# Cross-attention kernel, eight batches on one core: constants loaded inside the first batch's rounds, ScalarE issuing part of its stack, maxima of group 1 beside exponentials of group 0, and a fused last norm

## The chip, the core and the metric

One core of a Trainium2 chip. The metric is device time in microseconds (us). TensorE is PE, VectorE DVE, ScalarE ACT, GpSimd POOL, SyncE SP.

## The reference

For each of 8 batches of 512 rows and 256 columns:

```
q, k, v = x@Wq + bq, ctx@Wk + bk, ctx@Wv + bv      # 16 heads of 16
scores  = q k^T / 4, allowed where j < i           # strictly causal
ctx'    = softmax(scores) v                        # row 0 set to 0
y       = layer_norm(x + ctx'@Wo + bo, g1, b1n)
out     = layer_norm(y + relu(y@W1 + b1)@W2 + b2, g2, b2n)   # 1024 hidden
```

## The kernel before

All products outside attention are fp32, done as three matmuls of a high part and a low part. A weight or an input is loaded raw, ACT copies its high part, and DVE or POOL subtracts to get the low part. Q and K are split in three bf16 parts (`qk_part`: ACT writes hi, DVE the `rest`, ACT mid, POOL the last part). The parts are put on top of one another in `qk_stack` by DMAs of 64 KB, 12 per group of 4 heads, so that one bf16 matmul over 96 rows gives a score.

The work of a batch is 4 rounds, one per group, of 10 slots. In a slot PE makes a transposed score tile (`scores_for_exp`, tile `scores_T`) and ACT takes its exponential into `probs`. Beside it runs a unit `n` (`scores_for_maxima`: PE fills `scores`, DVE reduces it in `reduce_maxima` to `maxima`). After the ten units of a group PE transposes the maxima (`mT`), ACT and DVE write their negative as two bf16 parts in `shift`, and two 4 KB DMAs (`load_shift`) put them into `qk_stack` as two more rows. Only then can the group's exponentials begin. POOL masks the diagonal (`keep`), PE multiplies with V (`pv13`, `pv2`, `pv0`).

Tables (`FIRST`, `MAIN`, `NEXT`, `LAST`, `END`) say for every round and slot what each engine does; each engine executes its own list in that order. Pass -1 is the prologue, pass 0 holds the exponentials of batch 0 and the Q and K of batch 1, passes 1 to 7 also the output side of the batch before. In pass -1 the maxima of groups 0 and 1 are reduced (20 units), and each later round does 10 units, two groups ahead of its exponentials.

SP issues every DMA from one queue in a written order. In the prologue that is: inputs and weights, then ten constants (three columns, seven rows broadcast to 128 partitions), then the stack of groups 0 (12 loads), the inputs of batch 1, the stack of groups 1 and 2 (24), and the shift of group 0. In pass 0 the stack of group 3 and, once Q and K of batch 1 are there, the stacks of batch 1 follow, with the shifts between them. `probs` holds raw weights at first, and `v_aug` raw W2, so ACT waits for all low parts of the weights ahead of the first exponential.

After batch 7's last product each row tile t of `z` is normalized (`stat2`, `mv2`, POOL's `root2`, `xhat2`) and scaled by g2 and b2n: tiles 0 and 1 by POOL, tiles 2 and 3 together by DVE at the very end, with a store of two tiles behind each.

Of the kernel before, what the change touches and what calls it, by code (L numbers as in the profile page):

```python
# [56 lines left out]

FIRST = {
    "TENSOR": [
# [8 lines left out]
    ],  # L68
    "SCALAR": [
# [4 lines left out]
    ],  # L74
    "VECTOR": [
        {
         0: ["mv2 1", "n0", "n1", "mv2 2", "xhat2 1", "stat2 2", "z2", "xhat2 2", "z3", "mv2 3", "n2", "V0", "V1", "n3", "n4", "n5", "mT", "n6", "xhat2 3", "n7", "stat2 3", "oT", "K0", "n8", "n9", "Q0"]},
        {
         0: ["AT0", "stat1 0", "n0", "K1", "aW0", "stat1 1", "mT", "n1", "Q1", "n2", "xhat1 0", "mv1 0", "n3", "AT1", "mv1 1", "n4", "n5", "oT", "n6", "xhat1 1", "n7", "n8", "aW1", "n9"]},
        {  # L80
         0: ["yT0", "yT1", "n0", "n1", "h0", "n2", "n3", "n4", "oT", "mT", "n5", "n6", "h1", "h2", "h3", "n7", "h4", "n8", "n9"]},
        {
         0: ["z0", "n0", "stat2 0", "h5", "n1", "z1", "n2", "mv2 0", "mT", "n3", "h6", "h7", "n4", "n5", "n6", "oT", "xhat2 0", "n7", "stat2 1", "n8", "n9"]},
    ],
    "POOL": [
        {
# [114 lines left out]
         0: ["z0", "z1", "stat2 0", "mv2 0", "xhat2 0", "stat2 1", "mv2 1", "z2", "xhat2 1", "stat2 2", "mv2 2", "z3", "stat2 3", "mv2 3", "xhat2 2", "xhat2 3"]},  # L201
# [5 lines left out]
        {0: ["root2 0", "root2 1", "out 0", "root2 2"], 1: ["out 1"], 6: ["root2 3"]},  # L207
# [6 lines left out]
WARM_UP = 12  # L214
# [16 lines left out]

# [11 lines left out]

def batch_of(r, step):
# [36 lines left out]
def bass_xattn(nc, x_T_in, c_T_in, x, Wq, bq, Wk, bk, Wv, bv, Wo, bo, ln1_g, ln1_b, W1, b1, W2, b2, ln2_g, ln2_b, out):  # L281
# [8 lines left out]
    with ExitStack() as stack:  # L290
# [72 lines left out]
        const_loaded = sem("const_loaded")  # L363
        bias_loaded = sem("bias_loaded")
# [718 lines left out]
```

## Time and profile before

| | us |
|---|---|
| median of 3 runs | 621.98 (621.7 to 623.51) |
| profiled execution, its own time | 623.92 |
| its span, first to last instruction | 622.2 |
| PE busy | 568.1 (91%) |
| DVE busy | 457.4 (74%) |
| ACT busy | 363.5 (58%) |
| POOL busy | 324.9 (52%) |

The profiled execution took 1.72 us more than its span, and 1.94 us more than the median of the runs.

### The profile page before, as it was taken

Reading aid. Unit: us, or ns where it says so; the run is one execution under the profiler, and the core shown is the slowest. Engines: PE = TensorE matmul, PEld = TensorE weight load, DVE = VectorE, ACT = ScalarE, POOL = GpSimd, SP = SyncE. Lnnn points to the kernel's source line nnn. Section 1 sums busy time; section 2 is a strip of 40 time slices with the busy share of each in tenths; the row PEclk is TensorE's granted clock in tenths of the full one; section 3 lists DMA queues with packets and bytes.
Section 4 is the critical chain, followed back from the end, with each engine's and each line's share of the span. In section 5 each row is a group of like instructions: output and inputs, shape, how many; then the busy total and the mean of one; then the engine's idle time right before and its main releaser. Section 6 shows DMA issues by size and latency. Waiting matters only on the chain.

```text
span 622.2 us, 12291 instructions
## 1 busy us (share of the span) xinstructions
PE 568.1 (91%) x4076; PEld 384.1 (62%) x4076; DVE 457.4 (74%) x1607; ACT 363.5 (58%) x647; POOL 324.9 (52%) x441
## 2 busy tenths in 40 slices
PE   6279979999999999999999999999999999899795
PEld 3116425747775677647765677657765686566675
DVE  2396878886789777986789767977788769833845
ACT  3505746777366854778366844777376834584260
POOL 6643425652494635851494546851494515444753
PEclk8758979999999999999999999999999999989998
DMA  7673474263316513273316413263316312100001
GB/s 264 136 150 53 81 138 82 42 138 52 53 36 140 99 25 82 37 169 51 53 41 166 77 30 67 48 158 52 54 45 118 61 31 58 58 13 1 19 17 35
DMA packets 39007, 47.10 MB, mean 76 GB/s; under 512 B 11168, under 2 KB 22304, under 8 KB 38944
## 3 DMA queue, kind: packets, MB, share of 16 engines
q1 hardware_dynamic: 38944, 46.31, 35.5%
q8 instruction: 33, 0.54, 0.4%
q14 instruction: 30, 0.25, 0.1%
HBM read 16.65 MB, written 4.19 MB: 34 GB/s over the span
## 4 chain that ended last, share of the span: by engine, by line
PE 60%; DVE 19%; SPq 8%; issue 6%; ACT 3%; DMA 2%; POOL 1%; ACTq 0%; POOLq 0%; DVEq 0%
PE scratch L912 36%; PE o_ps L970 7%; PE scores_T L953 7%; SPq L439 7%; PE scores L934 7%; DVE scores L768 6%; PE scratch L977 2%; DVE stat L786 2%; ACT x_T_hi L705 2%; DVE maxima L768 1%; DVE y L800 1%; DVE x_T_lo L822 1%; DVE hid_lo L864 1%; DMA probs<-in_L_xattn_Wq_dram 1%; DVE rest L836 1%
## 5 line engine op out<-in xcount | busy, mean ns | idle before, releaser
L768 DVE CUSTOM_DVE_ANT_0 scores<-scores,mask 128x384 f32<-128x384 f32 (+3 forms) x512 | 239.5, 513 | 61.9 <-PE scores L934 60.5
L666 ACT ACTIVATE probs<-scores_T 128x512 f32<-128x512 f32 x320 | 181.1, 597 | 117.6 <-PE scores_T L953 114.0
L548 POOL TENSOR_SCALAR_AFFINE_SELECT probs<-probs 128x512 f32<-128x512 f32 x128 | 80.7, 642 | 186.1 <-ACT probs L666 186.1
L934 PE MATMUL scores<-qk_stack 96*128 96x384 bf16 (+3 forms) x512 | 124.2, 315 | 17.7 <-DMA qk_stack<-qk_part 11.6
L953 PE MATMUL scores_T<-qk_stack 98*128 98x384 bf16 (+3 forms) x512 | 119.2, 306 | 6.3 <-DMA qk_stack<-shift 4.9
L934 PEld LDWEIGHTS scores<-qk_stack 96*128 96x128 bf16 x512 | 40.1, 99 | 76.8 <-DVE maxima L768 32.7
L970 PE MATMUL o_ps<-probs,v_aug 128*32 128x512 f32 (+3 forms) x1024 | 85.4, 442 | 0.0
L912 PE MATMUL scratch<-w_hi,hid_hi 128*128 128x256 f32 x256 | 75.3, 294 | 1.4 <-ACT hid_hi L705 1.4
L953 PEld LDWEIGHTS scores_T<-qk_stack 98*128 98x128 bf16 x512 | 41.5, 99 | 52.0 <-issue 21.2
L912 PE MATMUL scratch<-w_lo,hid_hi 128*128 128x256 f32 x256 | 72.4, 283 | 0.0
L912 PE MATMUL scratch<-w_hi,hid_lo 128*128 128x256 f32 x256 | 72.2, 282 | 0.0
L768 DVE DVE_READ_ACCUMULATOR2_ANT maxima<- 128x1 f32 x512 | 71.7, 140 | 0.0
L822 DVE TENSOR_TENSOR hid_lo<-whole,hid_hi 128x512 fp32r<-128x512 f32 x64 | 48.5, 766 | 26.3 <-ACT hid_hi L705 26.2
L567 POOL TENSOR_TENSOR rstd<-ve,minus_half 128x1 f32<-128x1 f32 (+1 forms) x49 | 29.9, 612 | 70.4 <-DVE ve L795 70.4
L912 PE MATMUL scratch<-x_T_hi,w_hi 128*128 128x512 f32 x128 | 59.2, 463 | 6.4 <-DVE x_T_lo L822 6.2
L704 ACT ACTIVATE whole<-scratch,b_col 128x512 f32<-128x512 f32 x64 | 44.2, 690 | 20.8 <-PE scratch L912 17.1
L912 PE MATMUL scratch<-x_T_lo,w_hi 128*128 128x512 f32 x128 | 51.1, 399 | 0.0
L912 PE MATMUL scratch<-x_T_hi,w_lo 128*128 128x512 f32 x128 | 51.1, 399 | 0.0
L912 PEld LDWEIGHTS scratch<-w_hi,hid_hi 128*128 128x128 f32 x256 | 48.9, 191 | 3.5 <-ACT hid_hi L705 1.8
L912 PEld LDWEIGHTS scratch<-w_lo,hid_hi 128*128 128x128 f32 x256 | 49.0, 191 | 0.2
L912 PEld LDWEIGHTS scratch<-w_hi,hid_lo 128*128 128x128 f32 x256 | 48.9, 191 | 0.0
L970 PEld LDWEIGHTS o_ps<-probs,v_aug 128*32 128x32 f32 x1024 | 24.7, 109 | 32.1 <-issue 28.9
(120 smaller groups left out, 1055.8 us busy)
## 6 DMA issues: line engine op xcount, KB each, us to landing
qk_stack<-qk_part SPq DMA_DIRECT2D x384, 64.0 KB, 2.4
c_in<-in_ctx_T_dram SPq DMA_DIRECT2D x8, 512.0 KB, 5.6
x_in<-in_x_T_dram SPq DMA_DIRECT2D x8, 512.0 KB, 4.4
out_dram<-z SPq DMA_DIRECT2D x16, 256.0 KB, 4.1
y<-in_x_dram SPq DMA_DIRECT2D x7, 512.0 KB, 3.6
probs<-in_L_xattn_W_dram SPq DMA_DIRECT2D x1, 1024.0 KB, 9.2
v_aug<-in_L_xattn_W_dram SPq DMA_DIRECT2D x1, 1024.0 KB, 11.0
qk_stack<-shift SPq DMA_DIRECT2D x64, 4.0 KB, 1.7
```

The source lines that it names most:

```text
L439: queue.dma_start(qk_stack[DK * i:DK * (i + 1), :, g, 2 * e:2 * e + 2, :].rearrange("p a h n -> p a (h n)"), qk_part[rows, pq:pk + 4:pk + ...
L548: nc.gpsimd.affine_select(out=part, in_=part, compare_op=ALU.is_gt, fill=0.0, base=0, pattern=[[0, GH], [1, P]], channel_multiplier=-1).th ...
L567: nc.gpsimd.tensor_tensor(rstd[:, lo:hi], ve[:, lo:hi], minus_half[:, 0:hi - lo], ALU.pow).then_inc(done, 1)
L666: nc.scalar.activation(dst, bank, ACT.Exp, scale=SCALE).then_inc(exp_done, 1)
L704: nc.scalar.activation(whole[:, j % 2, :], src, **how)
L705: nc.scalar.activation(dst[:, k, :], src, **how).then_inc(scr_free[bank], 1)
L768: last = nc.vector.tensor_tensor_reduce(bank[:, at:at + w], bank[:, at:at + w], earlier, 1.0, LOWEST, ALU.add, ALU.max, top[:, h, qt:qt + 1])
L822: nc.vector.tensor_tensor(lo[:, k, :], whole[:, j % 2, :], hi[:, k, :].bitcast(fp32), ALU.subtract).then_inc(whole_lo, 1)
L912: last = nc.tensor.matmul(dst, lhs[a][k], rhs[b][k], start=(k == 0 and i == 0), stop=(k == chunks - 1 and i == 2))
L934: last = nc.tensor.matmul(bank[:, at:at + w], q_stack[0:STACK, g, h, P * qt:P * qt + P], k_stack[0:STACK, g, h, 0:w], start=True, stop=True)
L953: last = nc.tensor.matmul(bank[:, at:at + S - P * kt], k_stack[0:SHIFTED, r, h, P * kt:P * kt + P], q_stack[0:SHIFTED, r, h, P * kt:S], st ...
L970: last = nc.tensor.matmul(o_ps[32 * j:32 * j + 32, P * kt:S], v_aug[:, kt, head, :], probs[:, j, SEG[kt]:SEG[kt] + S - P * kt], start=(kt ...
```

## The change

The diff cut to its core:

```diff
+FILL = { ... }                 # plan of the prologue, of its own
+    "TENSOR": [{1: ["K0"], 3: ["K1"], 6: ["Q0"], 8: ["Q1"]}, {}, {},
+        {0: ["n0", "n1", "n2", "n3", "n4", "n5"], 1: ["n6", "n7"], 2: ["n8"], 4: ["n9"], 5: ["n10"],
+         7: ["mT", "n11", "n12"], 9: ["n13"]}],
 FIRST = { "TENSOR": [
-        {0: ["n0"], 1: ["n1", "V0"], 2: ["z2", "n2"], 3: ["V1", "pv13", "mT", "pv2", "n3", "oT"], ...
+        {0: ["n0", "n1", "V0", "n2", "n3"], 2: ["V1", "n4", "n5"], 4: ["n6"], 5: ["mT", "n7", "n8", "pv0", "n9"],
+         6: ["n10", "n11"], 9: ["n12"]},
...
-WARM_UP = 12
+WARM_UP = 14
-        raw_2 = v_aug[:]...
+        raw_2 = [y[:], z[:]]
-        WEIGHTS_BY_DVE = 4
+        WEIGHTS_BY_DVE = 2
...
-            sp.dma_start(c_in[:], c_cols[0]).then_inc(c_loaded, 16)
+            sp.dma_start(c_in[:, 0, :], c_cols[0][:, 0, :]).then_inc(c_first[0], 16)
             load_weight(0, Wk)
+            sp.dma_start(c_in[:, 1, :], c_cols[0][:, 1, :]).then_inc(c_first[1], 16)
+            load_weight(1, Wq)
             sp.dma_start(x_in[:], x_cols[0]).then_inc(x_loaded, 16)
-            load_weight(1, Wq)
...
+            def load_constants(r):
+                if r == 0:
+                    load_row(bo_row[:], bo, rows_loaded)
+                    load_row(b1n_row, ln1_b, rows_loaded)
+                elif r == 1:
+                    load_row(b2_row[:], b2, rows_loaded)
+                    load_row(g1_row[:], ln1_g, rows_loaded)
+                elif r == 2:
+                    load_columns(g1_col, ln1_g)
+                    load_columns(b1n_col, ln1_b)
+                else:
+                    load_row(g2_row[:], ln2_g, last_rows_loaded)
+                    load_row(b2n_row[:], ln2_b, last_rows_loaded)
+                    load_columns(b1_col, b1)
...
             def load_stack(b, g):
+                halves = range(1) if (b, g) == (0, 0) else range(2)
...
                     if rep == -1 and r == 1:           # ACT
+                        act.wait_ge(qk_hi, 4)
+                        act.wait_ge(qk_mid, 4)
+                        for i in range(6):
+                            if i == 4:
+                                act.wait_ge(qk_lo, 4)
+                            load_product(nc.scalar, 0, 1, i)
...
+                            elif name == "shift":      # ACT, groups 0 and 1 of batch 0
+                                wait_released(act, it, rep, r, "mT")
+                                load_shift(nc.scalar, (r + 1) % GROUPS, (r + 1) % 2)
...
+                    if kind == "mv2" and b == BATCHES - 1:
+                        nc.vector.scalar_tensor_tensor(z[:, i, :], z[:, i, :], mv[:, i, 0:1], g2_row[:], ALU.subtract,
+                                                       ALU.mult).then_inc(z_scaled, 1)
+                elif kind == "xhat2" and b == BATCHES - 1:
...
+                    nc.vector.scalar_tensor_tensor(z[:, i, :], z[:, i, :], rstd[:, i:i + 1], b2n_row[:], ALU.mult,
+                                                   ALU.add).then_inc(z_ready, 1)
```

Further: the low parts of Wv, Wo and W1 are made by POOL in 12 pieces of 128x256 in the prologue (Wv and Wo were DVE's), those of W2 in 8 pieces (`ff`) inside pass 0. The units no longer belong to a round: each round takes the next ones, 14 in the prologue, then 13, 12, 11 and 10 in pass 0, so that the lead of two groups is back at its end. In pass 0 K and Q of batch 1 all stand in round 1. POOL clears `v_aug` at the very start, and `qk_stack`'s rows of ones after Q and K. The last batch is stored in four stores.

What SP issues after the weights, in the program before (`probs`, `v_aug` are raw weights; L439 is a stack load):

```order
L484 DMA g_col<-in_L_xattn_ln_g_dram 128x2x1
L484 DMA b1n_col<-in_L_xattn_ln_b_dram 128x2x1
L484 DMA b_col<-in_L_xattn_b_dram 128x8x1
L487 DMA bv_row<-in_L_xattn_bv_dram 128x256
L487 DMA bo_row<-in_L_xattn_bo_dram 128x256
L487 DMA g_row<-in_L_xattn_ln_g_dram 128x256
L487 DMA z<-in_L_xattn_ln_b_dram 128x256
L487 DMA b_row<-in_L_xattn_b_dram 128x256
L487 DMA g_row<-in_L_xattn_ln_g_dram 128x256
L487 DMA b2n_row<-in_L_xattn_ln_b_dram 128x256
L439 DMA qk_stack<-qk_part 16x2x1024 x12
```

The same place and what follows to the second round of pass 0, in the changed program (L472 is a stack load, L478 a shift):

```order
L510 DMA z<-in_L_xattn_W_dram 128x4x256
L472 DMA qk_stack<-qk_part 16x2x1024 x6
L524 DMA bv_row<-in_L_xattn_bv_dram 128x256
L472 DMA qk_stack<-qk_part 16x2x1024 x12
L487 DMA x_in<-in_x_T_dram 128x2x512
L488 DMA c_in<-in_ctx_T_dram 128x2x512
L472 DMA qk_stack<-qk_part 16x2x1024 x24
L524 DMA bo_row<-in_L_xattn_bo_dram 128x256
L524 DMA whole<-in_L_xattn_ln_b_dram 128x256
L478 DMA qk_stack<-shift 1x16x128 x2
L472 DMA qk_stack<-qk_part 16x2x1024 x12
```

Nine constants have moved behind the stacks, six of the twelve loads of group 0 have left the queue, and so have the shifts of groups 0 and 1.

ACT around its first exponential, in the changed program (in the program before it issued no DMA, and `shift` waited for the constants and all low parts):

```order
L806 ACTIVATE qk_part<-rest 128x512 [waits scr_free0]
L472 DMA qk_stack<-qk_part 16x2x1024 [waits qk_mid,qk_hi]
L472 DMA qk_stack<-qk_part 16x2x1024 x3
L472 DMA qk_stack<-qk_part 16x2x1024 [waits qk_lo]
L472 DMA qk_stack<-qk_part 16x2x1024
L740 ACTIVATE wv_hi<-probs 128x512 [waits weight_loaded2]
L740 ACTIVATE wo_hi<-probs 128x512 [waits weight_loaded3]
L740 ACTIVATE w_hi<-probs 128x2048 [waits weight_loaded4]
L772 ACTIVATE shift<-scratch 16x128 [waits scr_full1]
L478 DMA qk_stack<-shift 1x16x128 [waits scr_free1]
L761 ACTIVATE probs<-scores_T 128x512 [waits st_full,ff_weight_lo,vo_lo]
L747 ACTIVATE x_T_hi<-x_in 128x1024 [waits x_loaded]
```

The two halves of W2's high part and the second shift load stand between these rows too, and are left out here.

## Rows read from the trace of the kernel before

**Rows 1.** Busy time by stage: window, its us, engines, PEclk, DMA share, GB/s

```profile
9.18:20.08 10.90, 8.87 (x24) 6.26 (x24) 4.17 (x5) 6.00 (x9) 6.18 (x4) 0.69 0.85 268
...
34.00:44.00 10.00, 7.78 (x24) 1.65 (x23) 9.93 (x45) 1.21 (x2) 4.11 (x7) 0.50 0.75 121
...
47.00:62.20 15.20, 14.79 (x83) 10.20 (x84) 9.92 (x38) 8.44 (x16) 4.98 (x8) 0.88 0.32 54
62.20:74.00 11.80, 10.76 (x83) 4.78 (x85) 9.79 (x34) 9.25 (x19) 6.91 (x9) 1.00 0.32 52
74.00:86.00 12.00, 8.10 (x69) 3.48 (x61) 9.16 (x42) 6.14 (x12) 2.98 (x5) 0.95 0.79 172
86.00:98.20 12.20, 12.16 (x87) 5.08 (x88) 8.98 (x36) 7.71 (x14) 2.58 (x5) 0.77 0.42 68
...
167.00:236.40 69.40, 67.95 (x511) 47.23 (x510) 55.82 (x202) 44.48 (x82) 38.88 (x54) 1.00 0.38 77
```

**Rows 2.** The chain of waits up to pass 1: start, us, what

```profile
45.18 1.69 DMA qk_stack<-shift
...
84.19 1.70 DMA qk_stack<-shift
...
106.07 3.70 DMA y<-in_x_dram
```

**Rows 3.** Timeline of SP's queue: start, time of the issues together, what

```profile
6.79 4.05 SPq L484 DMA_DIRECT2D g_col<-in_L_xattn_ln_g_dram  x1
...
15.88 0.43 SPq L487 DMA_DIRECT2D bo_row<-in_L_xattn_bo_dram  x1
...
20.08 7.83 SPq L439 DMA_DIRECT2D qk_stack<-qk_part  x12
...
44.55 1.22 SPq L467 DMA_DIRECT2D qk_stack<-shift  x2
...
65.98 8.67 SPq L439 DMA_DIRECT2D qk_stack<-qk_part  x12
```

**Rows 4.** Timeline of the prologue, all engines

```profile
9.19 3.51 POOL L637 MEMSET qk_stack<- 32x4096 f32 x1
9.24 0.63 ACT L648 ACTIVATE wq_hi<-probs 128x512 fp32r<-128x512 f32 x1 [2.96 <-DMA probs<-in_L_xattn_Wq_dram]
...
9.52 0.44 PE L912 MATMUL scratch<-c_T_lo,wk_hi 128*128 128x512 f32 x1
...
9.76 0.63 PE L912 MATMUL scratch<-c_T_hi,wk_lo 128*128 128x512 f32 x1
...
10.18 0.63 PE L912 MATMUL scratch<-c_T_hi,wk_hi 128*128 128x512 f32 x1
...
19.39 0.67 ACT L686 ACTIVATE qk_part<-scratch,bq_col 128x512 bf16<-128x512 f32 x1
...
20.14 0.75 DVE L836 SCALAR_TENSOR_TENSOR rest<-scratch,bq_col,qk_part 128x512 f32<-128x512 f32 x1 [1.33 <-ACT qk_part L686]
20.93 0.63 ACT L711 ACTIVATE qk_part<-rest 128x512 bf16<-128x512 f32 x1 [0.87 <-DVE rest L836]
...
21.64 1.16 POOL L562 TENSOR_TENSOR qk_part<-rest,qk_part 128x512 bf16<-128x512 f32 x1 [0.80 <-ACT qk_part L711]
...
38.06 0.14 DVE L768 DVE_READ_ACCUMULATOR2_ANT maxima<- 128x1 f32 x1
...
40.48 2.77 POOL L555 TENSOR_TENSOR x_T_lo<-x_in,x_T_hi 128x256 fp32r<-128x256 f32 x4 [5.77 <-ACT x_T_hi L652]
```

**Rows 5.** Timeline of the last us, DVE and POOL

```profile
616.49 1.07 POOL L567 TENSOR_TENSOR rstd<-ve,minus_half 128x1 f32<-128x1 f32 x2
...
617.08 0.93 DVE L800 TENSOR_SCALAR z<-z,mv,rstd 128x256 f32<-128x256 f32 x2 [0.25 <-POOL rstd L567]
618.12 0.69 DVE L807 TENSOR_TENSOR z<-z,g_row 128x512 f32<-128x512 f32 x1
618.92 0.69 DVE L810 TENSOR_TENSOR z<-z,b2n_row 128x512 f32<-128x512 f32 x1
```

More of the change, by code:

```diff
@@ L45 @@
 PV_ORDER = (0, 1, 3, 2)
+FILL = {
+    "TENSOR": [
+        {1: ["K0"], 3: ["K1"], 6: ["Q0"], 8: ["Q1"]},
+        {},
+        {},
+        {0: ["n0", "n1", "n2", "n3", "n4", "n5"], 1: ["n6", "n7"], 2: ["n8"], 4: ["n9"], 5: ["n10"],
+         7: ["mT", "n11", "n12"], 9: ["n13"]},
+    ],
+    "SCALAR": [
+        {0: ["K0", "K1", "mid K0", "Q0", "mid K1", "Q1", "mid Q0", "mid Q1"]},
+        {},
+        {},
+        {0: ["mT", "shift"]},
+    ],
+    "VECTOR": [
+        {0: ["K0", "K1", "Q0", "Q1"]},
+        {},
+        {},
+        {0: ["n0", "n1", "n2", "n3", "n4", "n5", "n6", "n7", "n8", "n9", "n10", "mT", "n11", "n12", "n13"]},
+    ],
+    "POOL": [
+        {0: ["last K0", "last K1", "last Q0", "last Q1"]},
+        {},
+        {},
+        {},
+    ],
+}
 FIRST = {
     "TENSOR": [
[8 rows of a table removed]
[8 rows of a table added]
     ],
     "SCALAR": [
[4 rows of a table removed]
+        {0: ["hi x"], 1: ["hi c"], 3: ["mT"], 4: ["shift"]},
+        {0: ["K0", "mid K0", "Q0", "K1", "mT", "mid Q0", "mid K1", "Q1", "mid Q1", "o"]},
+        {0: ["o"], 1: ["mT"]},
+        {0: ["hi x", "mT", "o"]},
     ],
     "VECTOR": [
+        {0: ["n0", "n1", "V0", "n2", "n3", "V1", "n4", "n5", "n6", "mT", "n7", "n8", "n9", "n10", "n11", "n12"]},
         {
[L77 to L83, printed above, removed]
[3 rows of a table added]
     ],
     "POOL": [
-        {
[4 rows of a table removed]
[4 rows of a table added]
     ],
@@ L229, in scratch_order @@
     return [(r, name) for r in range(GROUPS) for s in range(SLOTS) for name in plan(rep)["TENSOR"][r].get(s, [])
-            if name not in PV_TILES and name not in UNITS]
+            if name not in PV_TILES and name not in PER_ROUND]
 def qk_order(rep):
@@ L241, in round_of, with shift_by_scalar @@
     return next(r for r, n in scratch_order(rep) if n == name)
+def shift_by_scalar(rep, r):
+    return any("shift" in names for names in plan(rep)["SCALAR"][r].values())
 def batch_of(r, step):
@@ L441, in load_product, with load_shift @@
                  .then_inc(stack_loaded[g][e], 16)
+        def load_shift(queue, g, parity):
+            for part in range(2):
+                queue.dma_start(q_stack[STACK + part:STACK + part + 1, g, :, :].rearrange("o h (t n) -> o (h t) n", t=QT),
+                                shift[:, parity, part, :]).then_inc(shift_loaded[g], 16)
         block = stack.enter_context(nc.Block())
@@ new lines, in iteration @@
+                        hi, lo = w1_s
+                        pool.wait_ge(weight_hi, 5)
+                        for k in range(KD):
+                            for part in range(FF // D):
+                                cols = slice(D * part, D * part + D)
+                                nc.gpsimd.tensor_tensor(lo[:, k, cols], raw_1[:, k, cols], hi[:, k, cols].bitcast(fp32),
+                                                        ALU.subtract).then_inc(ff_weight_lo, 1)
+            nc.gpsimd.memset(v_aug[:, :, :, DK:2 * DK], 0.0).then_inc(v_cleared, 1)
@@ L753, in split_weights, with reduce_maxima @@
                 nc.vector.tensor_tensor(lo[:], raw, hi[:].bitcast(fp32), ALU.subtract).then_inc(weight_lo, 1)
-            def reduce_maxima(it, r, s):
-                m = 4 * it + r + 2
+            units = itertools.product(range(GROUPS * BATCHES), range(SLOTS))
+            def reduce_maxima(m, s):
                 dve.wait_ge(nat_full, SLOTS * m + s + 1)
-                bank, top = scores[:, s % 2, :], maxima[:, r % 2, :, :]
+                bank, top = scores[:, s % 2, :], maxima[:, m % 2, :, :]
                 if s < 4:
@@ L879, in iteration @@
             def iteration(it, rep):
+                if rep == 2:
+                    dve.wait_ge(last_rows_loaded, 32)
                 for r in range(GROUPS):
```

217 lines of the change are left out of this document (130 added, 87 removed), and 29 rows, old and new, of the table FIRST.

## The prediction

> **What bounds the kernel now.** I read the busy time by stage first. From pass 1 on a batch takes 69.40 us and PE is busy for 67.95 of them [rows 1], so those passes have no room, the change leaves their tables alone, and whatever pass 1 starts earlier the end comes earlier by. The room is ahead of pass 1, before about 98.2 us, and behind the last product. Second, the chain of waits: ahead of pass 0's first exponential it is SP's queue up to the shift of group 0, whose second load lands at 46.87 [rows 2]; in pass 0 it is SP again, up to the shift of group 3 at 84.19 [rows 2]. Third, SP's queue itself: group 0's stack is issued from 20.08, group 0's shift only at 44.55, behind 24 more stack loads, although the last of its maxima was read at 38.20 [rows 3, 4]. The stack of batch 1's group 0 starts at 65.98, when batch 1's Q and K are done [rows 3]. In the stage 74 to 86 PE is busy for 8.10 of 12.00 us, waiting for the shift of group 3, and in the next stage its granted clock averages 0.77 [rows 1].
>
> **The change, by steps, each with the time at which it is done.**
>
> *Q and K of batch 0.* The first four transfers, 1.5 MB, are the same in another order; the last of them let ACT go on at 9.24 [rows 4]. Now x is the last. Its two high halves are half of ACT's 1.05 us each, so x is ready, with two low pieces of 0.69 behind the first half, near 11.4; K0 and K1 need only the halves of ctx and Wk, which at an even rate to 9.24 are in by 5 to 6; with a copy of 0.5 and a low half of 0.7 K0 can begin at about 7.4. Before, PE's first matmuls of K0 start 0.24 us apart (9.52, 9.76), then 0.42 (10.18) [rows 4]: PE had idled since its warm-up and its granted clock fell from the 2.4 to the 1.2 GHz level; it averages 0.69 in that stage [rows 1]. Two more warm-up matmuls join to K0, so I take six matmuls at 0.24 = 1.4 us for a product. Q0 is then done at 12.8 and Q1 at 14.2. Behind it come ACT 0.67, DVE 0.75, ACT 0.63 and POOL 1.16 [rows 4]: hi at 15.0, mid at 16.4, lo at 17.6, against 20.06, 21.56 and 22.80 before. At the 1.2 GHz level a product costs 1.1 more, and Q1 would be some 3 us later: that is the bad end.
>
> *Stack of group 0.* Before, 12 issues of 0.65 from SP [rows 3], and the first maxima at 29.66, since the first loads stood in the DMA engines behind seven broadcast rows. Now SP issues 6 and ACT 6, and only bv's row is left, behind them. Issue alone: from 16.4, five at 0.65, landed some 2.4 later (the shift pair: 44.55 to 46.87), about 21.7 to 22.0. But one queue alone keeps the 16 engines at a 0.75 share in 34 to 44 us [rows 1], one load each 0.65: 12 loads need 12 x 0.65 x 0.75 = 5.9 us of engines whoever issues them, so two queues end at about 15.0 + 5.9 + 2.4 = 23.3. Group 0's first half is wanted first; I take 22.5. What an issue costs on ACT no row shows; the ends are SP's 0.43 (a row) and 4.05 (a column with all the weights ahead of it) [rows 3]. I take 0.65, since it is the same load into a queue as empty. The Trainium skill, DMA: Bandwidth & Descriptors, "Rules for kernel authors", says that spreading DMAs over issuing engines gives no bandwidth and only saves issue time; the trace's 0.75 share agrees. By that rule the second queue saves at most the 3.9 us of issue, and by the engines' share about 2.0 of it.
>
> *Maxima of group 0.* 29.66 to 38.20 is 8.54 us for ten units [rows 4], paced by DVE: 22.5 + 8.5 = 31.0. Group 1's stack follows group 0's on SP and is there at about 30.
>
> *Shift of group 0.* PE, ACT and DVE took about 1.2 together where nothing held them; two issues and the landing 2.3 [rows 2, 3]. No stack stands ahead of it on ACT's queue: 31.0 + 1.2 + 2.4 = 34.6, against 47.0. Cover: ACT's weight copies run from 20.3 to about 25.4. POOL clears the ones (3.51) from 17.6 and makes 12 pieces at 0.69 (2.77 for 4) [rows 4]: 21.1 + 8.3 = 29.4, at a price of 0.8 each 30.7. So the low parts, which the first exponential waits for, have 4 us to spare; beyond that each us is lost one for one.
>
> *Round 0 of pass 0.* It was 15.20 us with DVE busy for 9.92 and PE for 14.79 at clock 0.88 [rows 1]. It loses K0 and Q0 (2 x 1.4 of PE, and the stops of ACT's exponentials behind them) and gets three units more, 0.79 of DVE each. DVE then has 13 x 0.79 + 0.7 + 0.7 + 0.3 = 12.0. Ends: 12.0 and 15.2 + 2.4 = 17.6. I take DVE's 12.0 and 0.7 for its start, as the part removed is where it waited: 47.3.
>
> *Round 1.* Q and K now stand at its head. ACT's list there is one exponential, four copies of 0.67 and three of 0.63, shift 0.3, with DVE's rests between: the last hi about 7.5 us in (ends 6.5 and 9), 54.8. That starts the stack of batch 1 on SP, 65.98 before. The round lasts about 16 (11.80 before, plus what left round 0 and two units): to 63.3.
>
> *SP to the shift of group 3.* Before, 65.98 to 85.9, all issue: 12 + 2 + 12 + 2 and a landing. Two rows stand in it now, 0.43 each [rows 3]: 54.8 + 19.9 + 0.9 = 75.6. Round 2, 11 units, ends near 73, so PE still waits, for 2 to 3 us. Late here: the stack of batch 1's group 1 waits until round 1's scores are issued (62.5), no later than SP comes to it (63.3).
>
> *Round 3 and what stands behind.* 12.20 as before [rows 1]: pass 1 starts at 87.8 against 98.2. Columns and rows of rounds 2 and 3 (0.4 to 0.7 each) go where SP had waited; the shift for pass 1 lands about 86. **Gain ahead of pass 1: 10.3.**
>
> *The last norm.* After the last reciprocal root (616.49 + 1.07 = 617.56) there were two normalizations (0.93), two double tiles of 0.69 and gaps, to 619.61 [rows 5]. Now one fused instruction, about 0.45; the other goes beside POOL's root. Ends at 618.05, **gain 1.5**; the extra store is issued earlier, at no cost.
>
> **Sum.** 622.2 - 10.3 - 1.5 = 610.4 of span. The profiled execution's own time 623.92 becomes 612.1; the median of the runs, 1.94 lower, 610.2.
>
> **Rivals.**
>
> *A, given back in pass 0.* The units and products moved from prologue to rounds 0 and 1 cost what they look like: round 0 at 17.6, batch 1's last hi 9 us in instead of 7.5. For it: DVE is in order and PE waits in its own list for DVE's reading of a unit. Against: DVE was busy for 9.92 of 15.20. 4.9 + 1.5 later, less nothing on SP: 616.6.
>
> *B, more.* PE keeps the high clock and no longer waits for group 3's shift. The two stages 74 to 98.2 hold 3.9 us of idle PE and 0.23 x 12.2 = 2.8 of clock [rows 1]. For it: round 2 has one unit more, and SP comes earlier. Against: SP's chain is as long as before. 610.2 - 5.7 = 604.5.
>
> *C, slower: SP stalls on the constants.* One mechanism: each of the seven to nine small loads now inside pass 0 can hold SP as the first column did, 4.05 us [rows 3], and what waits behind it is the stack of batch 1, then `y`'s load, which is on the chain at 106.07 [rows 2] ahead of POOL's work for pass 1. Seven of the nine stand on the chain; 7 x 3.6 = 25, less 11.8, less 3 that SP had idle: 632. It decides from about 2.1 us a load (14.8 over seven). For it: two of ten loads were that slow. Against: they had more than 4 MB outstanding ahead; the row behind them took 0.43.
>
> *D, the change does not do what it says*: the first exponentials still start near 47, because POOL's pieces or `v_aug`'s wait holds them. POOL's pieces would need 2.1 us each instead of 0.69. Only the tail is left: 620.5, no difference.
>
> **How the numbers follow.** Forecast 0.58, A 0.18, B 0.15, C 0.05, D 0.04. Predicted is 610.2. The low end is B's; the high end is A's, which also covers the 3 us of the cold products and 2 for ACT's issues at up to 1 us. What a measurement can tell from no change is 0.3%, 1.9 us: faster 0.92, same 0.03, slower 0.05.
>
> **What would show it.** Matmuls of K0, K1, Q0, Q1 about 0.24 apart and Q1's hi copy at 15.0; the first maxima at 22.5; the first exponential near 35; SP's stack of batch 1 near 55; group 3's shift landed near 76; pass 1's first exponential near 88; a batch still 69.3 to 69.4; one DVE instruction behind the last root. Wrong would be a first exponential after 40, a round 0 of over 15, or an SP issue of over 2 us between the stacks of pass 0.

## The result: the tail gained what was forecast, the stretch ahead of pass 1 hardly anything

| | before | after |
|---|---|---|
| median of 12 runs each, us | 622.01 (620.8 to 623.79) | 619.13 (618.19 to 623.18) |
| ratio, 95% interval | | 0.9963 [0.995, 0.9975] |
| profiled span, us | 622.2 | 620.3 |
| last matmul, us | 615.39 | 615.39 |

The changed kernel is faster by some 0.4%. The forecast was 610.2 with a range of 604.5 to 616.6: the sign was right, the size was not, and 619.13 lies above the range. In the two profiles the last matmul stands at the same time, so between them the whole difference of span, 1.9 us, is behind it. The profiled execution of the changed kernel took 622.01, which is 2.9 above the median of its runs, where that of before was 1.9 above its own.

Busy time by stage, after (columns as in [rows 1]): the wait for the first exponential, the four rounds of pass 0, and a batch.

```profile
31.80:37.70 5.90, 1.97 (x5) 0.35 (x4) 3.17 (x10) 0.27 (x1) 0.25 (x1) 0.50 0.95 206
38.50:52.90 14.40, 12.24 (x73) 7.68 (x72) 11.20 (x46) 7.67 (x13) 7.04 (x11) 0.84 0.44 79
52.90:69.90 17.00, 15.00 (x101) 7.93 (x103) 12.46 (x49) 11.01 (x21) 8.55 (x11) 1.00 0.27 45
69.90:82.90 13.00, 10.44 (x75) 4.70 (x79) 8.98 (x39) 6.27 (x12) 4.67 (x8) 0.87 0.74 169
82.90:96.70 13.80, 11.24 (x73) 4.23 (x77) 9.41 (x43) 7.21 (x13) 5.75 (x9) 0.79 0.47 78
165.20:234.50 69.30, 67.37 (x508) 46.76 (x503) 55.19 (x199) 44.45 (x80) 38.84 (x54) 1.00 0.37 78
```

The passes behind pass 0 kept their tables. Measured from ACT's first exponential of one pass to that of the next, passes 4 to 6 last 69.3 us in both profiles. Passes 1 to 3 last 65.1, 69.9 and 69.8 in this execution against 64.5, 69.3 and 69.3 before; e3, e4, e5 and e12 below have the same tables there and take 64.6, 69.3 and 69.3. So 1.7 us of this profile belong to this one execution, and what held it is open. Pass 0 has grown from some 49.6 us to 58.2. The next two fences are the chain of waits and the timelines of ACT and SP, after (columns as in [rows 2] and [rows 3]).

```profile
20.99 3.92 DMA qk_stack<-qk_part
...
33.71 3.96 DMA qk_stack<-shift
37.67 0.14 issue
37.80 0.58 PE scores_T L1069
```

```profile
15.56 5.09 SPq L472 DMA_DIRECT2D qk_stack<-qk_part  x6
17.55 4.05 ACTq L472 DMA_DIRECT2D qk_stack<-qk_part  x6
...
29.09 0.45 SPq L487 DMA_DIRECT2D x_in<-in_x_T_dram  x1
29.58 0.48 SPq L488 DMA_DIRECT2D c_in<-in_ctx_T_dram  x1
...
33.10 1.22 ACTq L478 DMA_DIRECT2D qk_stack<-shift  x2
60.12 0.68 ACT L781 ACTIVATE qk_part<-scratch,bq_col 128x512 bf16<-128x512 f32 x1
61.10 8.16 SPq L472 DMA_DIRECT2D qk_stack<-qk_part  x12
...
79.43 1.22 SPq L478 DMA_DIRECT2D qk_stack<-shift  x2
```

The reader is to see three things: ACT issues its last load of group 0's stack from 20.99, and it has landed 3.92 later; the second load of group 0's shift takes 3.96, where that of before took 1.69 [rows 2]; and batch 1's last hi part, at 60.12 to 60.80, ends just ahead of SP's stack at 61.10, which needs it.

The table that the rest of this document goes by is the **lead**: how much earlier than in the profile of before ACT's first exponential of each round starts (before: 47.63, 62.17, 73.75, 86.58, and 97.19 for pass 1). A lead that shrinks from one column to the next was given back in the round between them. The times are read from ACT's timeline.

| lead in us at | round 0 | round 1 | round 2 | round 3 | pass 1 |
|---|---|---|---|---|---|
| forecast | 12.4 | 14.9 | 10.7 | 10.4 | 10.3 |
| after | 9.1 | 9.3 | 3.8 | 3.7 | 0.5 |
| e3, more matmuls in the prologue | 10.4 | 10.9 | 5.4 | 4.0 | 1.5 |
| e4, inputs of batch 1 later | 10.7 | 9.1 | -1.6 | -1.8 | -4.1 |
| e11, constants back in the prologue | 5.7 | 6.2 | 0.7 | 0.3 | -2.9 |
| e12, SP issues all of the stack | 8.0 | 8.7 | 3.2 | 1.8 | -0.7 |
| e5, K0 and Q0 in round 0 | 9.1 | 6.1 | 0.9 | -0.7 | -4.2 |
| e10, same counts, spread out | 9.4 | 9.9 | 1.4 | 0.3 | 0.0 |
| e7, round 3 laid out as before | 8.4 | 9.0 | 3.5 | 3.1 | 3.0 |
| e2, 20 units in the prologue | 8.1 | 8.4 | 8.4 | 6.4 | 5.5 |
| e6, e2 with K and Q in round 1 | 8.6 | 11.5 | 7.5 | 6.3 | 5.9 |
| e8, e2 with group 3's shift on ACT | 8.5 | 8.2 | 8.2 | 11.0 | 8.4 |
| e9, e6 with e8's and e3's edits | 8.3 | 12.5 | 8.6 | 11.4 | 7.9 |

### The profile page after: what moved, and what is told of

It is laid out like the page before. It is cut to its first block, busy times and chain, and to the rows that moved or that the text cites. A ratio compares the mean times of both kernels' runs of the same rounds, so it can differ in the third digit from the quotient of the medians.

```text
span 620.3 us, 12327 instructions
## 1 busy us (share of the span) xinstructions
PE 567.9 (92%) x4078; PEld 383.8 (62%) x4078; DVE 456.3 (74%) x1608; ACT 364.6 (59%) x650; POOL 327.4 (53%) x455
## 4 chain that ended last, share of the span: by engine, by line
PE 61%; DVE 21%; issue 6%; ACT 4%; DMA 3%; POOL 2%; ACTq 1%; SPq 0%; POOLq 0%; DVEq 0%
PE scratch L1027 36%; DVE scores L881 8%; PE o_ps L1086 8%; PE scores_T L1069 8%; PE scores L1050 7%; PE scratch L1093 2%; DVE stat L899 2%; DVE maxima L881 2%; ACT x_T_hi L800 2%; DMA qk_stack<-shift 2%; DVE y L921 1%; DVE hid_lo L976 1%; DMA x_in<-in_x_T_dram 1%; DVE x_T_lo L934 1%; DVE y L981 1%
## 5 line engine op out<-in xcount | busy, mean ns | idle before, releaser
L881 DVE CUSTOM_DVE_ANT_0 scores<-scores,mask 128x384 f32<-128x384 f32 (+3 forms) x512 | 239.1, 513 | 64.5 <-PE scores L1050 63.4
L1050 PE MATMUL scores<-qk_stack 96*128 96x384 bf16 (+3 forms) x512 | 122.5, 314 | 16.4 <-DMA qk_stack<-qk_part 9.1
L1069 PE MATMUL scores_T<-qk_stack 98*128 98x384 bf16 (+3 forms) x512 | 119.6, 308 | 10.3 <-ACT probs L761 5.7
```

The lines of the kernel that those rows point to most:

```text
L881: last = nc.vector.tensor_tensor_reduce(bank[:, at:at + w], bank[:, at:at + w], earlier, 1.0, LOWEST, ALU.add, ALU.max, top[:, h, qt:qt + 1])
L1050: last = nc.tensor.matmul(bank[:, at:at + w], q_stack[0:STACK, g, h, P * qt:P * qt + P], k_stack[0:STACK, g, h, 0:w], start=True, stop=True)
L1069: last = nc.tensor.matmul(bank[:, at:at + S - P * kt], k_stack[0:SHIFTED, r, h, P * kt:P * kt + P], q_stack[0:SHIFTED, r, h, P * kt:S], st ...
```

## The experiments

The ratios are to the kernel before on the same chip. Experiments from different chips are compared by their ratios; 0.001 is 0.62 us. The runs of one kernel lie 1 to 6 us apart, so single steps of the profiles under 1 us carry no verdict. In the profiles with the change's Q and K, the last mid part alone, ahead of all that the experiments change, is done at 16.7 in one and at 17.5 in another.

### The tail alone

The kernel before with the fused last norm, its order of work and its four stores.

```diff
+                    if kind == "mv2" and b == BATCHES - 1:
+                        nc.vector.scalar_tensor_tensor(z[:, i, :], z[:, i, :], mv[:, i, 0:1], g2_row[:], ALU.subtract,
+                                                       ALU.mult).then_inc(z_scaled, 1)
```

> The kernel before with the last norm alone changed: two fused instructions a tile on DVE, the changed END table, four stores. If the tail is worth what its instructions say (two double tiles of 0.69 us and one normalization less behind the last root), 620.5, 1.5 us under the kernel before, and that is more than half of what the whole change brought. If the gain of the change comes from the front instead, 622 with the end no earlier against the last product.

620.94, ratio 0.9969 [0.9952, 0.9986]. From the last matmul to the end of the span it takes 4.9 us (615.63 to 620.5), as after; before it took 6.8 (615.39 to 622.2). DVE and POOL at the end, after (compare [rows 5]):

```profile
616.74 0.47 DVE L911 SCALAR_TENSOR_TENSOR z<-z,mv,g_row 128x256 f32<-128x256 f32 x1
616.90 0.72 POOL L637 TENSOR_TENSOR rstd<-ve,minus_half 128x1 f32<-128x1 f32 x1 [2.15 <-DVE ve L908]
617.66 0.48 DVE L916 SCALAR_TENSOR_TENSOR z<-z,rstd,b2n_row 128x256 f32<-128x256 f32 x1 [0.44 <-POOL rstd L637]
```

One DVE instruction stands behind the last root, which ends at 617.62, and it ends at 618.14. The tail alone gives 0.31 of the 0.37%: what the rest of the change does is within the noise.

### Which part of the opening made the first exponential 9 us earlier

Constants: all ten back in front of group 0's stack.

```diff
+            for r in (2, 0, 1, 3):
+                load_constants(r)
+            load_row(bv_row[:], bv, bv_loaded)
...
-                    if rep == 0:
-                        load_constants(r)
```

> The changed kernel with all ten constants issued in the prologue again, behind the weights and ahead of the stacks. If the rows clog the DMA engines as they did before (the first stack loads took 7.3 us to land), the first unit starts at 26 to 27 us instead of 23.3 and the first exponential near 41 instead of 37.8. How much of these 3 us is left in the time tells how tight pass 0 is: 622 if all, 620 or less if it is slack there.

623.99, ratio 1.0015 [1.0002, 1.0027]: 0.0052 (3.2 us) above the change. SP's timeline:

```profile
14.78 1.69 SPq L524 DMA_DIRECT2D b2n_row<-in_L_xattn_ln_b_dram  x1
16.52 1.52 SPq L528 DMA_DIRECT2D b_col<-in_L_xattn_b_dram  x1
18.08 0.87 SPq L524 DMA_DIRECT2D bv_row<-in_L_xattn_bv_dram  x1
18.99 11.57 SPq L472 DMA_DIRECT2D qk_stack<-qk_part  x18
```

Q and K are done as in the change, but SP comes to the stack 3.4 us later, the first unit starts at 28.19 instead of 23.31, 4.9 later, and the lead at round 0 is 3.4 smaller, since group 0's shift then landed in 2.59 us and not in 3.96. Moving the constants is worth 3.4 us. Inside pass 0 they cost SP 0.43 to 0.59 each in the change's trace.

Stack: SP issues all twelve loads, ACT none.

```diff
-                halves = range(1) if (b, g) == (0, 0) else range(2)
+                halves = range(2)
...
-                        for i in range(6):
-                            if i == 4:
-                                act.wait_ge(qk_lo, 4)
-                            load_product(nc.scalar, 0, 1, i)
```

> The changed kernel with all twelve loads of group 0's stack issued by SP and none by ACT. The first half of the group is issued about as early, the second 2 to 3 us later: the third unit waits, the first exponential comes 1 to 1.5 us later, about 39. If both queues were held by the DMA engines and not by issue, it is under 0.5 us. The time is 619 to 620.5.

622.86, ratio 0.9994 [0.9976, 1.0012]: 0.0031 (1.9 us) above the change. The DMA engines from 18.8 to 21.6 us (columns as in [rows 1]), the change first, and then e12's chain at the shift of group 0:

```profile
18.80:21.60 2.80, 0.00 (x0) 0.00 (x0) 0.00 (x0) 0.00 (x0) 2.80 (x1) 0.56 0.91 179
```

```profile
18.80:21.60 2.80, 0.00 (x0) 0.00 (x0) 0.00 (x0) 2.63 (x3) 2.72 (x2) 0.50 0.64 102
```

```profile
33.66 5.13 DMA qk_stack<-shift
```

Its first unit starts earlier, at 21.64. Of these 1.7 us, 0.8 stood there before any stack load, since Q and K were done earlier in this execution (the last mid part at 16.70 instead of 17.47). The rest is group 0's first half, which is alone in the DMA engines: its loads land in 2.3 to 2.6 us, against 2.3 to 3.3 in the change. Its maxima are done at the same time (31.8 against 31.9), so behind Q and K they are 0.7 later. The first exponential is 1.1 later, and the chain shows where: the shift took 5.13 to land instead of 3.96, because SP, with six more loads to issue, comes to the inputs of batch 1 at 31.49 instead of 29.09, right ahead of the shift at 33.03. So ACT's half of the stack brings some 0.7 us by itself and 1.2 by its effect on the shift; the earlier Q and K hide 0.8 of that in this profile. The Trainium skill, DMA: Bandwidth & Descriptors, "Rules for kernel authors", has it that a second issuing engine adds no bandwidth and saves only issue time. The trace agrees in this sense: one queue of 64 KB loads left the engines at a share of 0.64, two brought it to 0.91, each load then took longer to land, and of the 3.9 us of issue that SP was spared 0.7 reached the maxima.

Shift: batch 1's inputs are loaded behind the stack of group 2 instead of ahead of it, and ACT and POOL take them up later.

```diff
-                    load_inputs(1)
                     load_stack(0, 2)
+                    load_inputs(1)
...
-        {0: ["hi x"], 1: ["hi c"], 3: ["mT"], 4: ["shift"]},
+        {3: ["mT"], 4: ["shift", "hi x"], 5: ["hi c"]},
...
-        {0: ["ff 0", "lo x", "keep 0", "lo c", "keep 1", "keep 2", "keep 3"]},
+        {0: ["ff 0", "keep 0", "lo x", "keep 1", "lo c", "keep 2", "keep 3"]},
```

> The changed kernel with the 1 MB of batch 1's inputs issued behind the stack of group 2 instead of ahead of it, and ACT's and POOL's work on them later in round 0. Theory 3, group 0's shift took 4.0 us to land instead of 1.7 because these inputs were in the DMA engines: the first exponential starts 1.5 to 2.2 us earlier (about 36.5). If that carries to pass 1 the time is 617.3; if, by theory 1, pass 0 is paced by something else, it is lost again by round 2 and the time stays at 619.

625.03, ratio 1.0032 [1.0016, 1.0048]: slower, and it shows two things. The two fences are the DMA engines of the change from 32 to 38 us in 40 slices (busy tenths, GB/s), and the chain of e4.

```profile
DMA  9999999999989797999988998396946877367736
GB/s 355 369 341 396 396 369 369 369 355 424 355 82 137 82 164 109 154 181 183 181 128 132 183 140 125 57 183 111 167 84 138 164 123 109 82 109 123 109 68 123
```

```profile
33.18 2.96 DMA qk_stack<-shift
36.27 0.58 PE scores_T L1069
...
53.40 2.09 POOL c_T_lo L625 x3
55.63 2.90 PE scratch L1027 x6
```

In the change 341 to 424 GB/s were moving until 33.6, while ACT began to issue the shift at 33.10, and the engines stay at nine tenths or so until 36; in e4 the inputs stood behind it, the engines' share was 0.66 in 32.5 to 36.2, and the shift landed in 2.96. The first exponential came 1.5 us sooner, 1.0 of it by the landing; 0.5 stood there before the shift was issued (32.56 against 33.10). But POOL now ended `c_T_lo` 2.4 us into round 1, and K0 waited for it: round 1 took 22.3 us, at a clock of 0.79 where the change had 1.00, and round 0 took 16.1. The 1 MB of inputs cannot simply go later; between the shift and K0 there is hardly a free place.

Clock: matmuls that nothing reads, one behind each unit from n3 and ten behind n13, keep PE at work in the prologue.

```diff
+                                if rep == -1 and int(name[1:]) >= 3:
+                                    for _ in range(10 if name == "n13" else 1):
+                                        nc.tensor.matmul(o_ps[:, 0:3 * P], mask[:, 0, :], mask_row[:, 0:3 * P],
+                                                         start=True, stop=True)
```

> The changed kernel with matmuls of 384 columns that nobody reads: one behind each unit of the prologue from the fourth on, and ten ahead of the first exponential. Theory 2, PE's 1.2 GHz level at the start of pass 0 (38 to 43 us) is what made round 0 last 14.4 us and not 12.7: the first V product takes 1.4 instead of 2.7, round 0 is 1.5 to 2.5 us shorter and the time about 617. Theory 1: round 0 is paced by DVE's units and waits in PE's order, under 1 us of it comes back, 618.5 to 619.

618.68, ratio 0.992 [0.9889, 0.9951], whose interval touches that of the change. Round 0 began 1.3 us earlier, but 0.7 of that stood already in Q and K (the last mid part at 16.73), ahead of the added matmuls. It was 14.04 instead of 14.40 long, although the clock averaged 0.76 instead of 0.50 from 38 to 43 us and 0.89 instead of 0.84 over the round. But e7, e11 and e12, without these matmuls, took 14.0, 14.1 and 13.9 for the same table, so the part of the clock that they gave back shows no gain in that round. What the part that is left costs (0.89 is still below 1.00) was not tested; e6's round 0 had 0.87 and took 11.7. Of the 2.7 us between the two profiled spans 1.0 is there at pass 1, and the rest is about what the three long passes of the change's profile cost.

By the traces of before and after, the 9.1 us come from three places: the first unit starts 6.3 us earlier (23.31 against 29.66), the shift is issued 1.2 us behind the last maxima of group 0 instead of 6.4, since no stack stands ahead of it on its queue, and 2.3 are lost as issue and landing took 4.6 instead of 2.3. No run puts this shift back on SP, so its part is read from the two traces and not shown by an experiment.

### The units that were moved

Twenty units in the prologue, and the tables of pass 0 as before, with ten units a round, K0 and Q0 in round 0 and the shift of group 1 back on SP.

```diff
-         7: ["mT", "n11", "n12"], 9: ["n13"]},
+         7: ["mT", "n11", "n12"], 9: ["n13", "n14", "n15", "n16", "n17", "n18", "n19"]},
```

> The changed kernel with the pass 0 of the kernel before: 20 units in the prologue, ten a round, K0 and Q0 of batch 1 back at the end of round 0, the shift of group 1 back on SP. Theory 1, what was gained up to the first exponential is given back because six units and all of K and Q were moved into pass 0's first rounds: the first exponential 4 us later than in the changed kernel (about 42), but pass 0 lasts 50 us again instead of 58, pass 1 starts near 92 instead of 96.7, and the time is about 614.5. Rival, pass 1 starts near 97 whatever the front does, held by SP's stacks or by the transfers: pass 0 stretches again and the time stays at 619.

614.94, ratio 0.9867 [0.9841, 0.9893]: 0.0096, or 6.0 us, below the change. The first exponential is only 1.0 later. The change's prologue has a hole of 3.4 us, from 34.4 to 37.8, in which PE waited for the shift to land; six units fit in nearly free. PE in the change, and the same place in e2 (its first rows):

```profile
33.79 0.61 PE L1050 MATMUL scores<-qk_stack 96*128 96x512 bf16 x1 [0.44 <-DVE maxima L881]
37.80 0.58 PE L1069 MATMUL scores_T<-qk_stack 98*128 98x512 bf16 x1 [3.41 <-DMA qk_stack<-shift]
```

```profile
33.77 1.25 PE L1054 MATMUL scores<-qk_stack 96*128 96x512 bf16 x3 [0.44 <-DVE maxima L885]
35.23 0.61 PE L1054 MATMUL scores<-qk_stack 96*128 96x384 bf16 x2 [0.21 <-DVE maxima L885]
```

To tell the units from the place of K and Q, each was moved alone. The change with K0 and Q0 back at the end of round 0:

```diff
-         6: ["n10", "n11"], 9: ["n12"]},
+         6: ["n10", "n11"], 8: ["K0"], 9: ["n12", "Q0"]},
```

> The changed kernel with K0 and Q0 of batch 1 back at the end of round 0; the 14 units of the prologue and 13, 12, 11, 10 in pass 0 stay. If it is K and Q in one round that gave the gain back (round 1 lasts 17.0 instead of 11.6 us, and SP's stack of batch 1 starts at 61.1), the stack starts near 58, group 3's shift is in some 3 us earlier and the time is about 616. If it is the six units moved into pass 0, round 0 gets longer by what round 1 gets shorter and it stays within 0.7 of 619.

623.0, ratio 0.9998 [0.9978, 1.0019]: slower than the change. And e2 with K0 and Q0 at the head of round 1:

```diff
-        {0: ["K1", "n0"], ...
+        {0: ["K0", "Q0", "K1", "n0"], ...
```

> The kernel of the second experiment (20 units in the prologue, ten a round) with K0 and Q0 moved to the head of round 1, as in the change. By the first theory of the run beside it (K and Q in one round) 3 us are lost again, 618; by the second (the units) 615.5. With that run it makes a table of two by two with the changed kernel and the second experiment.

614.31, ratio 0.9856 [0.9824, 0.9889]. Of the four kernels, those with 14 units in the prologue and the new tables have ratios of 0.9963 and 0.9998, those with 20 units and the tables of before 0.9856 and 0.9867. Moving K and Q did no harm; moving six units, and what was laid out anew for it, cost 6.7 us with K and Q in round 1 and 8.1 with K0 and Q0 in round 0. Stages of e6:

```profile
39.00:50.70 11.70, 10.51 (x66) 6.98 (x65) 8.90 (x37) 7.56 (x13) 7.67 (x12) 0.87 0.42 70
50.70:66.20 15.50, 14.13 (x97) 7.67 (x100) 10.75 (x39) 11.04 (x20) 8.18 (x10) 1.00 0.33 59
66.20:80.30 14.10, 8.95 (x70) 3.82 (x71) 9.45 (x44) 6.37 (x12) 4.51 (x7) 0.97 0.70 161
80.30:91.30 11.00, 10.96 (x73) 4.46 (x75) 8.34 (x33) 7.08 (x13) 2.92 (x5) 0.73 0.51 87
```

Round 0 with ten units and no product of Q or K takes 11.70, and with thirteen 14.40: 0.9 us each (0.7 to 0.8 by e7, e10 and e12, where it takes 13.9 to 14.0). Round 1 has two more in the change and takes 1.5 more. Round 2 is shorter in the change (13.00 against 14.10), since e6 waits there for the shift of group 3, as its list of waits shows (below: us, times, longest); without that wait ten units take 10.0 (e8, below). Round 3 has ten in both, and takes 13.80 against 11.00.

```profile
PE scores_T L1073 <- DMA qk_stack<-shift: 4.2, 1, 4.2
```

That left the counts and the layout to be told apart. First the layout of round 3 as before, with the lists of ACT, DVE and POOL that belong to it:

```diff
-        {0: ["pv13"], 1: ["pv2", "mT", "n0"], 2: ["n1", "n2", "oT", "n3", "n4"], 3: ["n5", "n6"], 7: ["n7", "n8"],
-         8: ["pv0"], 9: ["n9"]},
+        {0: ["n0"], 1: ["n1"], 2: ["mT", "n2"], 3: ["n3"], 4: ["n4", "pv13", "n5", "pv2"],
+         5: ["n6"], 6: ["oT", "n7"], 7: ["n8"], 8: ["pv0"], 9: ["n9"]},
```

> The changed kernel with round 3 of pass 0 laid out over the slots as in the kernel before (the same ten units and products, spread one by one instead of four units and oT in slot 2). Round 3 lasts 13.8 us in the changed kernel, 10.6 before, with PE idle for 1.7 of four us at 86 to 90 and then at 1.2 GHz until 97.7. If the layout does that, round 3 is 2 to 3 us shorter and the time about 616.6; if the clock falls by the wait for group 3's shift alone, it stays at 619.

617.3, ratio 0.9898 [0.9865, 0.9932]. Round 3 takes 10.7 instead of 13.8. So of the 6.7 us between the change and e6, 4.0 are round 3's table (0.0065). The other 2.6 (0.0042) belong to rounds 0 to 2, counts and layout together, and they are not clear of the noise: the intervals of e6 and e7 overlap. One stage of e7, two of the change within round 3, and a wait of each in round 3 (engine, line, what it waited for: us, times, longest), the change's first:

```profile
83.40:94.20 10.80, 9.04 (x74) 3.68 (x77) 9.96 (x44) 7.23 (x14) 3.81 (x6) 1.00 0.49 78
```

```profile
86.00:90.00 4.00, 2.27 (x14) 1.16 (x15) 3.93 (x16) 1.32 (x3) 1.22 (x2) 1.00 0.51 83
90.00:94.00 4.00, 3.53 (x20) 1.53 (x22) 2.61 (x15) 2.69 (x5) 1.83 (x4) 0.60 0.40 76
```

```profile
ACT probs L761 <- PE scores_T L1069: 7.0, 6, 1.8
```

```profile
ACT probs L761 <- PE scores_T L1069: 2.9, 3, 1.4
```

With four units in slot 2, behind one in slot 1, DVE is busy for 3.93 of 4.00 us and PE, which waits in its own list for DVE to read them, for 2.27; ACT's exponentials wait behind. Then the granted clock falls from the 2.4 GHz level, and averages 0.60 in the next four us. Spread one by one, DVE and PE run side by side at clock 1.00. The clock is the lesser part: e6's round 3, spread too, took 11.00 at a clock of 0.73.

Then the counts: 14, 13, 12, 11 and 10 as in the change, but one or two to a slot, with round 3 as in e7.

```diff
-        {0: ["n0", "n1", "V0", "n2", "n3"], 2: ["V1", "n4", "n5"], 4: ["n6"], 5: ["mT", "n7", "n8", "pv0", "n9"],
-         6: ["n10", "n11"], 9: ["n12"]},
+        {0: ["n0", "n1"], 1: ["n2", "V0"], 2: ["n3", "n4"], 3: ["V1", "n5", "mT"], 4: ["n6"], 5: ["n7", "pv0", "n8"],
+         6: ["n9"], 7: ["n10"], 8: ["n11"], 9: ["n12"]},
```

> The changed kernel with the same counts (14 units in the prologue, then 13, 12, 11, 10) but laid out one or two to a slot in all four rounds, with K and Q at the head of round 1. Theory, the layout costs (four or five units in one slot make PE wait for DVE while ACT has no exponential): rounds 0, 1 and 3 each lose 1 to 3 us, pass 1 starts near 92 and the time is 615. Rival, the number of units moved costs: DVE's work per round is the same, so only round 3's part comes back, 617.3 as with round 3 alone.

622.05, ratio 0.9993 [0.9977, 1.0008]: not better than the change but 0.003 above it. Round 3 gained what e7 says (10.9 us) and round 1 lost more (20.1). Round 0, spread too, took 14.0, as in e7 and e12 (14.0 and 13.9), which keep the change's layout of it: in round 0 the count costs, and the layout does not show. The first stretch of round 1:

```profile
52.30:60.00 7.70, 5.10 (x25) 3.48 (x23) 5.01 (x19) 3.08 (x5) 3.12 (x4) 0.99 0.01 2
```

Here three units stood in a row between K1 and the transposed maxima, and the last product of Q behind those (in the change the units stand between the products). PE's `mT` started at 60.34, 8.1 us into the round, where the change had it at 5.1, and ACT waited 3.7 us for it; so batch 1's last hi ended 11.7 us into the round (7.9 in the change, 7.5 in e6), the DMA engines were idle (0.01) and the stack of batch 1 was late. So spreading alone is no cure; e10 differs from e6 by the counts and by that place, and which of the two costs more in round 1 is not separated.

### Behind the units: SP's queue

e2 with the shift of group 3 issued by ACT, not by SP behind 24 loads of batch 1's stack, and with its DVE half earlier in round 2.

```diff
-        {0: ["yT0", "yT1", "h0", "h1", "h2", "o", "h3", "h4", "mT"]},
+        {0: ["yT0", "yT1", "h0", "h1", "h2", "o", "h3", "h4", "mT"], 2: ["shift"]},
...
-         0: ["yT0", "yT1", "n0", "n1", "h0", "n2", "n3", "n4", "oT", "mT", "n5", ...
+         0: ["yT0", "yT1", "n0", "n1", "mT", "h0", "n2", "n3", "n4", "oT", "n5", ...
```

> The kernel of the second experiment with the shift of group 3 issued by ACT behind the third exponential of round 2, instead of by SP behind 24 stacks. There PE waits for it from about 75 to 79.5 us. If that wait ends round 2 and nothing stands behind it, round 3 starts near 76, pass 1 near 88 and the time is 611 to 612. If SP's stacks of batch 1 are wanted next anyway, it is one us or less, 614.

614.23, ratio 0.9847 [0.981, 0.9883]. Its round 2 as a stage, then ACT's timeline, then SP's:

```profile
65.60:75.60 10.00, 8.62 (x69) 3.50 (x66) 8.63 (x40) 6.28 (x13) 3.91 (x7) 1.00 0.83 209
```

```profile
69.15 1.15 ACTq L482 DMA_DIRECT2D qk_stack<-shift  x2
```

```profile
77.59 8.41 SPq L476 DMA_DIRECT2D qk_stack<-qk_part  x12
86.04 1.23 SPq L482 DMA_DIRECT2D qk_stack<-shift  x2
```

In e2 SP issued this shift at 77.10. Round 3 starts at 75.58 instead of 80.17, and pass 1 only 2.9 earlier, at 88.84: the next shift stands behind the next twelve loads, until 87.27. The profiled run was this kernel's best (611.45); the ratios of e2 and e8 differ by 0.0020 (1.2 us), within their intervals. The wait is gone from the trace; how much of it reaches the end is open.

All together: e6's place of K and Q, e8's shift, e3's matmuls (eight at the end, behind n19).

> What the runs so far point to, together: 20 units in the prologue, ten a round laid out one by one, K and Q of batch 1 at the head of round 1, group 3's shift from ACT, and matmuls nobody reads between the prologue's units and ahead of the first exponential. If the savings stand behind one another (pass 1 at 91.3 us in the run with K and Q in round 1, 2.9 less from the shift, 1 to 1.5 less from PE's clock), pass 1 starts near 87.3 and the time is 609.5 to 611. If they are the same wait seen twice, it stays at 613 to 614, where two of them are alone.

613.78, ratio 0.9852 [0.9832, 0.9872]. It beats both kernels by over 1%, but not e6 or e8: the lead is 12.5 at round 1 and 11.4 at round 3, and 7.9 at pass 1, where e8 alone has 8.4. From one bound to the next the gains do not add.

## Why the prediction was wrong, step by step

*Q and K of batch 0, right within 1.1 us.* x was ready at 11.75 (11.4), the matmuls of Q0 0.23 apart (0.24), the last hi done at 15.53 (15.0), mid at 17.47 (16.4).

*Stack and first maxima, late by 0.8.* 23.31 instead of 22.5: an issue on ACT is 0.61 to 0.74 us (0.65 taken), but the mid parts, for which most of the loads wait, were 1.1 late, and the loads took up to 3.3 on SP's queue and 3.92 on ACT's to land, not the 2.4 of the shift pair. The 0.75 share that the forecast set beside the second queue is of one queue alone and could not bear the rule out; the rows that can are those of e12 (0.91 against 0.64). Maxima: 8.5 us, as forecast, to 31.9 (31.0).

*Shift of group 0: a size missed.* Issue and landing, taken as 2.4 ("No stack stands ahead of it on ACT's queue"), were 4.6, from 33.10 to 37.67. ACT's queue was empty, but the 16 engines behind it were not: SP had put 1 MB of inputs in them three us before. First exponential 37.8, not 34.6. Of the 3.2 missed, 0.9 come from the maxima, 2.2 from this term.

*Round 0: the step that failed in kind.* "DVE then has 13 x 0.79 + ... = 12.0; I take DVE's 12.0 and 0.7 for its start". DVE's sum was near (11.20 busy) and the round took 14.40, or 15.1 from PE's first `scores_T` at 37.8, where the forecast starts it. I let the busiest engine's sum stand for the length of a round in which PE, DVE and ACT wait for one another by turns: DVE stood idle for the products of V, PE for DVE's reads, ACT for PE. Against e6 a unit costs 0.7 to 0.9 us there, no less than DVE's 0.79 for it: it hides behind nothing. The forecast took 2.5 us off the round; it lost 0.1.

*Round 1: 17.0 against 16.* The last hi was 7.9 us in (7.5), so the order of K and Q did what it should.

*SP to the shift of group 3: right in length, but not what round 3 waited for.* From the end of the last hi to the second load's landing at 81.8, 21.0 us passed, against 20.8. It came at 81.8 instead of 75.6 since it began 6.0 late. The forecast let round 3 begin there, with PE waiting 2 to 3 us behind a round 2 of some 9.7 (63.3 to 73). In the change PE does not wait for this shift at all; its first `scores_T` of round 3 starts 0.7 after the landing:

```profile
82.51 0.38 PE L1069 MATMUL scores_T<-qk_stack 98*128 98x512 bf16 x1
```

Round 2's own work took 13.0. With ten units and no wait it is 10.0 (e8). How much of the 3.0 between them is the one unit, how much the layout and how much the clock (0.87 against 1.00) is open. An earlier shift alone could have given little here. Round 2 as a whole was near the forecast (13.0 against 12.3) because its work took as long as the wait was to last.

*Round 3: the second step that failed.* "12.20 as before" took no account of the new table for that round, which packs units in slots 2 and 3. It took 13.80; e7 shows that the table did it, at 3.1 us in the profile and 0.0065 of ratio (4 us). Behind the last product the forecast was 1.5 and the two profiles show 1.9.

*The sum of it.* Of the 9.8 us of lead that are missing at pass 1, 3.3 were missing at the first exponential, round 0 cost 2.3 more than forecast, round 1 1.3, round 2 nothing and round 3 3.1. Two sums of the forecast are off as well: 98.2 less 87.8 is 10.4, and B's two terms, 3.9 and 2.8, make 6.7 and not 5.7, which would put the low end at 603.5.

*The rivals.* A, given back in pass 0, is what happened, but I priced it at 6.4 us (4.9 and 1.5) and it took nearly all of the lead: A assumed that only rounds 0 and 1 pay, and that the first exponential comes at 34.6. B's gap at group 3's shift is real in e2 and e6 (e8 removes it), but the change, whose round 2 is longer, has none. C is refuted: no constant took SP over 0.6 us in pass 0. D is refuted by the first exponential. The worst omission lies ahead of all rivals: that the six units could have stayed in the prologue at 1 us or less, because PE and DVE would wait for the shift's landing anyway. The trace of before had all of group 1's maxima in such a place, between the last maxima of group 0 at 38.2 and the shift's landing at 46.87.

## What to carry to other kernels

Before work is moved out of a stretch to shorten it, look whether it lies in the shadow of a wait that stays; here six units cost about 1 us where they stood, and 6.7 to 8.1 us where they went, with the tables written for them. In a round in which in-order engines hand work around, price an added piece by a measured round with and without it, not by the busiest engine's sum, and price every round whose table changes, also one with the same amount of work. A small transfer that gates a stage is late when a large one has just been put into the same engines from another queue.

## What the runs showed of the chip

- A 4 KB load on ACT's queue, where nothing stood ahead of it, landed by what the other queue had in flight: 1.6 and 1.7 us after its issue with the DMA engines idle (e11, the two loads of group 1's shift at 51.4, share 0.02), 2.96 behind stack loads alone (e4, share 0.66), 3.96 with 1 MB of inputs issued three us before (the change, share 0.98 from 33 to 37) and 5.13 with them issued just before (e12). On SP's queue the median of such loads over the change's trace is 1.7.
- Issuing a 64 KB load costs ACT 0.61 to 0.74 us, as it costs SP. Nine constants that held SP for up to 1.69 us each behind the weights (e11) cost it 0.43 to 0.59 each between the stacks of pass 0.
- PE's granted clock fell to the 1.2 GHz level behind stretches in which PE waited often (2.27 busy of 4.00 us at 86 to 90, then a clock of 0.50 from 91 to 97), and stayed at 1.00 in e7's round 3, where it was busy for 9.04 of 10.80. Cold stretches also move where the tables are the same. From pass 1's first exponential to the last matmul e6 takes 516.0 us and e9 518.5; the clock averages 1.00 from 490 to 550 us and 0.97 from 550 to 610 in e6, and 0.97 and 0.94 in e9. That is 0.03 of 60 us more below full speed in each of the two stretches, by which I estimate 3.6 us; e9 took 2.5 longer.
